# Cross-attention and quantised feed-forward on eight cores: products for the row maxima of two batches started twice, with a new order of work on every engine

**Profile.** One profiled execution on the slowest core, in us unless ns is written; L12 is line 12 of the kernel. 1 busy time (PEld: TensorE's weight loads), 2 busy tenths in 40 slices (PEclk: granted clock), 3 DMA queues, 4 the chain that ended last, 5 costly groups with the idle time before them and its releaser, 6 DMA issues.

```text
span 254.0 us, 6045 instructions; the slowest of 8 cores (250.1 to 254.0 us)
## 1 busy us (share of the span) xinstructions
PE 208.5 (82%) x1504; PEld 99.2 (39%) x1504; DVE 187.2 (74%) x347; ACT 164.0 (65%) x285; POOL 92.3 (36%) x79
## 2 busy tenths in 40 slices
PE   0744795889798875969999798999999889999864
PEld 0231141322222221324543222455645778756631
DVE  2488979876999898699998999756633987625541
ACT  0059404356898986688999676686686378634960
POOL 8300025340633994099122799001523400420000
PEclk9996579559999998699999999999999999999999
DMA  6977793256756499320673000032003213133111
GB/s 121 289 218 201 209 185 93 58 132 146 251 140 170 159 256 227 115 87 25 236 219 114 3 1 1 14 87 72 3 12 96 67 49 99 43 88 98 45 43 41
DMA packets 23345, 28.66 MB, mean 113 GB/s; under 512 B 2416, under 2 KB 17296, under 8 KB 23312
## 3 DMA queue, kind: packets, MB, share of 16 engines
q1 hardware_dynamic: 23312, 28.28, 40.5%
HBM read 15.52 MB, written 1.05 MB: 65 GB/s over the span
## 4 chain that ended last, share of the span: by engine, by line
PE 48%; DVE 20%; issue 16%; ACT 5%; DMA 4%; SPq 4%; DVEq 1%; POOL 1%; ACTq 0%; POOLq 0%
PE ring L578 10%; PE ring L526 9%; PE ring L539 8%; PE ring L502 8%; DVE maxima L1492 7%; PE ring L631 3%; PE ring L481 3%; PE ring L609 2%; DMA c_in<-in_ctx 2%; DMA stacks<-part 2%; SPq L316 2%; PE ring L587 2%; DVE xn L1541 1%; SPq L303 1%; ACT q_head L1160 1%
## 5 line engine op out<-in xcount | busy, mean ns | idle before, releaser
L1071 ACT ACTIVATE probs<-ring 128x512 f32<-128x512 f32 x128 | 72.3, 600 | 27.1 <-PE ring L526 25.9
L1492 DVE TENSOR_REDUCE maxima<-ring 128x1 bf16<-128x512 f32 x128 | 81.6, 680 | 9.3 <-PE ring L502 8.7
L502 PE MATMUL ring<-part,q_head 128*128 128x512 bf16 x128 | 53.1, 431 | 13.0 <-DVE maxima L1492 6.3
L526 PE MATMUL ring<-stacks 97*128 97x512 bf16 x128 | 51.0, 401 | 8.7 <-DVE maxima L1492 4.0
L539 PE MATMUL ring<-probs,v_ext 128*17 128x512 f32 x256 | 35.0, 620 | 0.6 <-ACT probs L1071 0.3
L502 PEld LDWEIGHTS ring<-part,q_head 128*128 128x128 bf16 x128 | 12.9, 102 | 48.1 <-issue 45.9
L526 PEld LDWEIGHTS ring<-stacks 97*128 97x128 bf16 x128 | 12.7, 99 | 36.2 <-issue 34.1
L1897 POOL TENSOR_TENSOR stage_b<-stage_b,c_in 128x512 f32<-128x512 f32 x8 | 10.2, 1286 | 26.2 <-DVE c_in L1595 26.2
L578 PE MATMUL ring<-xqT,wg 128*128 128x128 bf16 x256 | 18.7, 219 | 0.2 <-issue 0.2
L1897 POOL TENSOR_TENSOR stage_a<-stage_a,c_in 128x512 f32<-128x512 f32 x8 | 10.2, 1281 | 23.2 <-DVE c_in L1595 23.2
L1595 DVE SCALAR_TENSOR_TENSOR c_in<-c_in,ring 128x512 f32<-128x512 f32 x16 | 10.7, 682 | 10.0 <-PE ring L578 8.9
(11 more groups left out here) (116 smaller groups left out, 340.3 us busy)
## 6 DMA issues: line engine op xcount, KB each, us to landing
stacks<-part SPq DMA_DIRECT2D x48, 128.0 KB, 2.5
stage_a<-in_wg_t SPq DMA_DIRECT2D x8, 512.0 KB, 8.6
stage_b<-in_wu_t SPq DMA_DIRECT2D x8, 512.0 KB, 5.4
stage_a<-in_wd_t SPq DMA_DIRECT2D x8, 512.0 KB, 5.1
stage_b<-stage_b SPq DMA_DIRECT2D x32, 64.0 KB
stage_a<-stage_a SPq DMA_DIRECT2D x32, 64.0 KB
x_in<-in_x SPq DMA_DIRECT2D x4, 256.0 KB, 6.3
c_in<-in_ctx SPq DMA_DIRECT2D x4, 256.0 KB, 4.3
```

Source lines behind the costliest of these rows:

```text
L502: end(f"s{n}", b, pe.matmul(bank(f"s{n}", b)[:, :], q_head[:, h, 128 * c:128 * (c + 1)], part0[:, 1 + b % 2, :], start=True, stop=True))
L526: end(f"e{n}", b, pe.matmul(bank(f"e{n}", b)[:, :], k_stack[b % 2][0:STACK + 1, h, 128 * c:128 * (c + 1)], q_stack[b % 2][0:STACK + 1, h, ...
L1071: free(f"e{n}", b, act.activation(probs[:, n % 8, :], bank(f"e{n}", b)[:, :], ACT.Exp, scale=SCALE))
L1492: free(f"s{n}", b, dve.reduce_max(maxima[:, b % 2, c, h:h + 1], bank(f"s{n}", b)[:, :], AXX))
```

**Starting point.**

| what | value |
|---|---|
| time, median of 3 runs | 255.68 us (255.44 to 255.95) |
| the profiled execution, its own time | 255.55 us |
| its span on the slowest core | 254.0 us |
| span of the eight cores | 250.1 to 254.0 us |
| TensorE matmuls busy | 208.5 us (82%) |
| VectorE busy | 187.2 us (74%) |
| ScalarE busy | 164.0 us (65%) |
| GpSimd busy | 92.3 us (36%) |
| chain that ended last, TensorE / VectorE / issue | 48% / 20% / 16% |

**Task.**

```
x = x + xattn(layernorm(x), ctx)       # x, ctx: [32, 128, 512]
x = x + ffn(layernorm(x))

xattn: q = Wq x + bq; k = Wk c + bk; v = Wv c + bv   # 8 heads of 16 channels
       q, k = rope(q), rope(k)                        # on 8 of the 16 channels
       probs = softmax(q . k / sqrt(16))              # 512 x 512 for each head
       out = Wo (probs . v) + bo
ffn:   gate, up = bitlinear(x, w_gate), bitlinear(x, w_up)      # 512 -> 2048
       out = bitlinear(hadamard(silu(gate) * up), w_down)       # 2048 -> 512
bitlinear: 8-bit absmax quantisation of the rows, ternary weights
```

**Change tried.** In batches 0 and 1 every product for the maxima is preceded by one over the first 256 of its 512 columns, into the same bank with the same operands; the full product then overwrites it. Nothing reads the first result. These are 64 further matmuls. All engines get new lists, and the ring new banks. Batch 0's two subtractions of the split (`rest`, `third`) go from VectorE to GpSimd. The first x is loaded ahead of the first constants, and the first two contexts ahead of most of the other loads; the weight pieces are loaded in another order among the masks and stacks. TensorE runs the maxima products of batch 0 with fewer other products between them, and those of batch 1 in strict turns with the scores of batch 0. Scaling and clipping of weight pieces is divided otherwise among VectorE, ScalarE and GpSimd. At the end the first store is issued ahead of batch 3's regrouping. All transfers are still issued by SyncE.

```diff
+TWICE = (0, 1)
+TWICE_COLS = 256
...
-                end(f"s{n}", b, pe.matmul(bank(f"s{n}", b)[:, :], q_head[:, h, 128 * c:128 * (c + 1)],
-                                          part0[:, 1 + b % 2, :], start=True, stop=True))
+                q, k = q_head[:, h, 128 * c:128 * (c + 1)], part0[:, 1 + b % 2, :]
+                if b in TWICE:
+                    pe.matmul(bank(f"s{n}", b)[:, 0:TWICE_COLS], q, k[:, 0:TWICE_COLS], start=True, stop=True)
+                end(f"s{n}", b, pe.matmul(bank(f"s{n}", b)[:, :], q, k, start=True, stop=True))
...
 # SyncE, the beginning of its list
+            load_x(0)
             load_consts(0)
-            load_x(0)
+            load_c(0)
             load_consts(1)
-            load_c(0)
+            load_c(1)
             load_x(1)
-            load_c(1)
+            load_consts(2)
+            load_x(2)
+            for n in range(0, 3):
+                load_weight_sp(0, n)
             load_x(3)
-            load_x(2)
-            load_consts(2)
-            for n in range(0, 3):
-                load_weight(0, n)
...
 # TensorE, the beginning of its list
-            score_max(0, 0)
             bias_product()
-            score_max(0, 1)
+            for n in range(0, 6):
+                score_max(0, n)
             project(1, "q")
-            for n in range(2, 15):
-                score_max(0, n)
-            project(3, "k")
-            score_max(0, 15)
-            project_v(3)
-            score_max(0, 16)
-            max_transpose(0, 0)
-            for n in range(17, 20):
+            for n in range(6, 8):
                 score_max(0, n)
             project(2, "k")
-            score_max(0, 20)
+            project_v(2)
+            score_max(0, 8)
+            project(3, "k")
+            score_max(0, 9)
             project(2, "q")
-            for n in range(21, 28):
+            for n in range(10, 32):
                 score_max(0, n)
-            project_v(2)
-            for n in range(28, 32):
-                score_max(0, n)
-            for n in range(0, 2):
-                scores(0, n)
+            max_transpose(0, 0)
+            project_v(3)
             max_transpose(0, 1)
+            project(3, "q")
+            score_max(1, 0)
+            scores(0, 0)
+            score_max(1, 1)
+            scores(0, 1)
...
```

More of the change, by code:

```diff
@@ L371, in _ @@
[L371 to L376, removed]
+            stack_part(0, 2, 1)
+            stack_part(0, 2, 0)
+            for n in range(5, 8):
+                load_weight_sp(0, n)
+            mask(1, 1)
+            mask(1, 6)
+            mask(1, 4)
+            mask(1, 0)
+            mask(1, 5)
+            mask(1, 7)
+            mask(1, 3)
+            mask(1, 2)
@@ L393, in _ @@
[L393 to L400, removed]
+            for n in range(0, 2):
+                load_weight_sp(1, n)
+            for n in range(1, 3):
+                stack_part(1, n, 0)
+            mask(2, 0)
+            stack_max(0, 1)
+            for n in range(0, 3):
+                stack_part(1, n, 1)
@@ L401, in _ @@
+            for n in range(2, 5):
+                load_weight_sp(1, n)
+            for n in range(1, 4):
+                mask(2, n)
+            stack_max(1, 0)
+            load_weight_sp(1, 5)
+            mask(2, 4)
+            shift(3)
+            mask(2, 5)
+            for n in range(6, 8):
+                load_weight_sp(1, n)
+            mask(2, 6)
+            load_weight_sp(2, 0)
             mask(2, 7)
             stack_part(2, 0, 0)
-            load_weight(1, 6)
             stack_max(1, 1)
-            load_weight(1, 7)
+            load_weight_sp(2, 1)
@@ L417, in _ @@
+            stack_part(2, 2, 0)
+            load_weight_sp(2, 5)
             mask(3, 3)
             stack_max(2, 0)
[L419 to L423, removed]
+            mask(3, 4)
+            load_weight_sp(2, 6)
+            mask(3, 5)
+            load_weight_sp(2, 7)
+            stack_part(3, 1, 1)
             mask(3, 6)
-            load_weight(2, 6)
+            stack_part(3, 1, 0)
@@ L426, in _ @@
             stack_part(3, 0, 1)
-            load_weight(2, 7)
-            stack_part(3, 2, 1)
-            stack_part(3, 1, 0)
+            mask(3, 7)
+            stack_part(3, 0, 0)
             stack_max(2, 1)
[L431 to L435, removed]
+            for n in range(0, 2):
+                stack_part(3, 2, n)
+            for n in range(0, 2):
+                stack_max(3, n)
@@ L436, in _ @@
             regroup(0, 3)
             regroup(0, 1)
-            stack_max(3, 1)
+            regroup(0, 0)
             regroup(0, 2)
-            for n in range(0, 2):
-                regroup(n, 0)
+            regroup(1, 0)
             for n in range(2, 4):
@@ L448, in _ @@
             regroup(2, 1)
-            for n in range(0, 4):
+            store(0)
+            for n in range(0, 2):
                 regroup(3, n)
-            for n in range(0, 4):
+            regroup(3, 3)
+            regroup(3, 2)
+            for n in range(1, 4):
                 store(n)
@@ L764, in _ @@
             scores(1, 11)
+            for n in range(10, 12):
+                score_max(2, n)
+            scores(1, 12)
             score_max(2, 12)
-            for n in range(12, 14):
-                scores(1, n)
+            scores(1, 13)
             score_max(2, 13)
@@ new lines, in _ @@
+            scores(1, 26)
+            weigh(1, 5)
+            scores(1, 27)
+            score_max(2, 23)
+            scores(1, 28)
+            score_max(2, 24)
+            scores(1, 29)
+            score_max(2, 25)
+            scores(1, 30)
+            weigh(1, 6)
+            scores(1, 31)
+            gate_rows(0)
+            for n in range(26, 28):
+                score_max(2, n)
+            xq_transpose(0)
+            score_max(2, 28)
+            weigh(1, 7)
+            score_max(2, 29)
@@ new lines, in _ @@
+            scores(2, 21)
+            weigh(2, 4)
+            scores(2, 22)
+            score_max(3, 14)
+            gate_up(0, "up", 2, 0)
+            score_max(3, 15)
+            scores(2, 23)
+            gate_up(0, "up", 2, 1)
+            scores(2, 24)
+            score_max(3, 16)
+            weigh(2, 5)
+            scores(2, 25)
+            max_transpose(3, 0)
+            scores(2, 26)
+            score_max(3, 17)
+            scores(2, 27)
+            score_max(3, 18)
+            scores(2, 28)
@@ new lines, in _ @@
+            scores(3, 8)
+            gate_up(1, "gate", 1, 0)
+            scores(3, 9)
+            max_transpose(3, 1)
+            scores(3, 10)
+            gate_up(1, "gate", 1, 1)
+            scores(3, 11)
+            weigh(3, 1)
+            gate_up(1, "up", 1, 0)
+            scores(3, 12)
+            attn_out(2)
+            scores(3, 13)
+            gate_up(1, "up", 1, 1)
+            scores(3, 14)
+            gate_up(1, "gate", 3, 1)
+            scores(3, 15)
+            gate_up(1, "up", 2, 1)
@@ L978, in _ @@
             scores(3, 30)
-            gate_up(2, "up", 2, 0)
-            scores(3, 31)
+            gate_up(2, "gate", 2, 0)
+            hadamard_blocks(0, 0)
+            scores(3, 31)
+            hadamard_blocks(0, 3)
+            gate_up(2, "gate", 2, 1)
+            for n in range(1, 3):
+                hadamard_blocks(0, n)
+            gate_up(2, "up", 2, 0)
+            gate_up(2, "gate", 1, 0)
+            gate_up(2, "up", 2, 1)
+            weigh(3, 7)
+            gate_up(2, "gate", 1, 1)
@@ L991, in _ @@
-            hadamard_blocks(0, 1)
+            attn_out(3)
+            y_transpose(0, 1)
+            hadamard_blocks(1, 0)
+            down(0, 0)
+            hadamard_blocks(1, 3)
+            down(0, 1)
+            hadamard_blocks(1, 1)
+            down(0, 2)
             hadamard_tiles(2)
-            hadamard_blocks(1, 3)
-            hadamard_blocks(1, 1)
-            hadamard_blocks(1, 0)
-            hadamard_blocks(1, 2)
+            down(0, 3)
             xq_transpose(3)
             gate_rows(3)
-            for n in range(0, 2):
-                y_transpose(0, n)
@@ L1032, in _ @@
-            for n in range(1, 4):
-                down(1, n)
-            for n in range(2, 4):
-                hadamard_blocks(3, n)
-            y_transpose(2, 1)
-            y_transpose(2, 0)
-            for n in range(0, 2):
-                hadamard_blocks(3, n)
-            for n in range(0, 4):
+            hadamard_blocks(1, 2)
+            gate_up(3, "gate", 0, 0)
+            gate_up(3, "gate", 3, 0)
+            gate_up(3, "gate", 0, 1)
+            gate_up(3, "gate", 1, 0)
+            gate_up(3, "up", 0, 0)
@@ new lines, in _ @@
+            hadamard_blocks(2, 3)
+            hadamard_blocks(2, 1)
+            hadamard_rows(3, 3)
+            hadamard_blocks(2, 2)
+            hadamard_blocks(2, 0)
+            hadamard_rows(3, 2)
+            for n in range(0, 4):
+                down(1, n)
+            y_transpose(2, 0)
```

(263 more changed lines are left out.)

915 lines of the change are left out of this document (345 added, 570 removed), and 52 rows, old and new, of the table RING.

**Predicted.** The prediction took TensorE to bound the late stages and VectorE to be left on the early path; 255.7 - 1.2 (subtractions) - 0.5 (new orders) = 254.0 us, with a range of 250.8 to 257.6 us.

**After the run.** Faster: a run takes 2.9% less time than it did.

The changed kernel took 247.86 us (median of 4 runs, 246.67 to 249.37), the kernel before, run beside it, 255.56 us. The ratio is 0.9708 with a 95% interval of 0.9682 to 0.9735: 2.9% faster. The prediction was 254.0 us with a range down to 250.8 us, so the direction was right and the size was not. In some executions the cores of one half of the chip run at a lower granted clock and take longer; the ratios leave such executions out, the medians given beside them do not.

A forecast was written before the change was run, and what follows sets the result against it.

The forecast's parts named there:

- Step 1: Late stages: TensorE bounds them, busy 24.2 of 25 us from 175 to 200 us; the end moves as early stages shorten.
- Step 2: Batches 0 and 1: added half-width products fill TensorE's gaps waiting for VectorE, and a busier TensorE should keep its upper clock.
- Step 3: From 25 to 100 us: 9.4 us of clock and 6.1 plus 9.2 us idle cover 12.5 us of added products.
- The 9.4 us of clock: TensorE work saved at full clock: 5.7 us from 25 to 50 us and 3.7 us from 50 to 75 us.
- The rival that was held strongest: Clock drops as before, about half of batch 1's 6 us lands before TensorE-bound stages: 258.5 us; slower had chance 0.34.
- Step 4: Batch 0: VectorE loses 2.4 us of subtractions, 1.2 us of it counted as gained since GpSimd does them later.
- Step 5: All engines' new orders: 0.5 us gained, from the earlier first loads.

**Why the kernel became 7.7 us faster where 1.7 us were predicted.**

**The main cause: the new orders, not the second pass.** With the new orders and banks alone, without any second pass, the kernel took 247.34 us (ratio 0.9702, 0.9653 to 0.9751); with both it took 247.86 us (0.9708, 0.9682 to 0.9735). With the second pass alone on the old orders it took 254.27 us (0.9973, 0.9949 to 0.9996). The new orders, which bring new banks with them, take away idle time of TensorE: on the median core 45.6 us fell to 37.1 us, while its busy time changed little (205.6 and 206.6 us) and the span went from 251.6 to 243.6 us. By stretches the fall is 5.3 us between 12 and 50 us, 3.5 between 75 and 100 us and 1.7 between 100 and 150 us; behind 150 us 0.9 us is given back (medians of stretches don't add up to the median of the sums).

**Step 1: TensorE bounds the late stages, and the end moves by what the early ones lose.** Right as far as the end goes. From the last product of the last attention output to the start of the last final step the kernel before needs 50.0 us and the new orders 49.6 to 52.4 us on the four cores looked at; no gain lies there. From 175 to 200 us TensorE is busy 24.0 us of 25 in the changed kernel, as before with 24.2.

**Step 2: the second pass keeps the clock up.** The clock part was right from 25 to 50 us: on the new orders the median core's granted clock there is 0.72 without the pass and 1.00 with it. From 50 us on the new orders hold 1.00 without any pass, where the kernel before has 0.91, 0.96 and 0.93 in the three stretches up to 125 us; there the clock went up with fewer stops of TensorE and no pass. The Trainium skill, page "TensorE: Matmul & The Clock Gate", section "Part 1: The HAM clock gate", says that the gate follows how busy TensorE has been; the traces agree by the count of its work, with 85 matmuls from 25 to 50 us at 1.00 with the pass and 60 at 0.68 without it. The busy time alone would not show this (18.0 and 20.6 us), since the same product is busy for longer at the lower clock: in the kernel before, 8 maxima products took 3.51 us at 0.50 and 7 took 2.64 us at 1.00.

**Step 3: clock and idle time pay for the added products.** The 9.4 us of clock were counted as stock for the additions and not as a gain, and the net of the pass was put at 0. That agrees with what it brought: nothing that can be seen on the new orders (ratios 0.9702 without and 0.9708 with it) and 0.7 us on the old ones. The size of the additions was too small: an added product was busy for 0.28 us in the changed kernel and all 64 for 17.9 us, where 0.19 to 0.22 us and 12.5 us had been counted. It did not reach the time, because VectorE sets the pace from 25 to 50 us, as the prediction said: it is busy 22.4 us of 25 at a TensorE clock of 0.68 and 22.6 us at 1.00, with 40 instructions either way, and a faster TensorE only waits longer for banks. The rival that was held strongest, a clock that drops as before and a time of 258.5 us, lay outside the stated range, and its own terms add up to 258.7 us. Without the pass the clock did drop from 12 to 50 us, and the kernel took 247.34 us.

**Step 4: the two subtractions moved to GpSimd gain 1.2 us.** Not contradicted: with them back on VectorE the ratio is 0.9761 (0.9703 to 0.9819) in place of 0.9708 (0.9682 to 0.9735), 1.4 us more. TensorE's idle time from 12 to 25 us rose from 3.3 to 6.6 us. The intervals overlap, so the size is uncertain.

**Step 5: the new orders gain 0.5 us, from the earlier first loads.** This is the step that failed. The new orders gained (1 - 0.9702) x 255.1 = 7.6 us, the subtractions included, so about 6 us where 0.5 us was counted. The reason given is wrong too: with the old order of the first loads in the new kernel without the pass the time was 246.47 us (0.9628, 0.9581 to 0.9676), not slower. What went wrong is how the idle time was read. The 9.2 us that TensorE idles from 50 to 100 us were counted as room for added products. They were in part waits that another order takes away: from 75 to 100 us 5.8 us fell to 2.4 us with no product added (from 50 to 75 us it stayed at 3.2 us). That the gain would go past the lower end of the range was foreseen by no term.

**What in the orders does it.** The largest single piece that was priced is how VectorE's list meets those of TensorE and GpSimd. VectorE takes the row maxima of each score tile out of one of the eight PSUM banks, and only then can TensorE use that bank again. In the kernel before, batch 0's residual, centring and quantisation stand with one maximum between each two steps. VectorE's work there, from 91 to 101 us on the slowest core (count, busy us, mean ns):

```profile
L1492 DVE TENSOR_REDUCE maxima<-ring 128x1 bf16<-128x512 f32 x6 | 3.9, 682 | 0.3 <-issue 0.3
L1541 DVE TENSOR_SCALAR xn<-x_in,mv 128x512 f32<-128x512 f32 x1 | 2.2, 2170 | 0.0
L254 DVE TENSOR_SCALAR wg<-wg 128x1024 bf16<-128x1024 int16 x1 | 1.0, 1042 | 0.0
```

VectorE is busy 9.2 us from 90 to 100 us, but reads only 6 maxima in 10 us, and TensorE, whose list waits for them, does 2.6 us of work from 95 to 100 us; then its clock is at 0.50 for 5 us. The columns are length, busy us of TensorE's matmuls, its weight loads, VectorE, ScalarE and GpSimd, then granted clock, DMA share and GB/s:

```profile
90.00:95.00 5.00, 3.87 (x17) 1.14 (x17) 4.90 (x8) 4.33 (x8) 4.90 (x5) 1.00 0.97 256
95.00:100.00 5.00, 2.60 (x14) 0.61 (x13) 4.33 (x7) 4.20 (x9) 2.65 (x2) 0.94 1.02 213
100.00:105.00 5.00, 4.53 (x18) 1.28 (x19) 3.90 (x10) 2.42 (x5) 0.00 (x0) 0.50 0.80 231
```

The longest single wait of TensorE there is this one, and it ends with the maximum that VectorE starts at 99.64 us, behind the 2.17 us subtraction and a 0.69 us reduction:

```profile
PE ring L526 <- DVE maxima L1492: 2.3, 1, 2.3
```

The new orders have 8 maxima in 10 us around the beginning of the same block (one core, from 87.5 us), and TensorE works on (slowest core):

```profile
L1506 DVE TENSOR_REDUCE maxima<-ring 128x1 bf16<-128x512 f32 x8 | 5.1, 686 | 0.0
```

```profile
90.00:95.00 5.00, 4.15 (x27) 1.12 (x25) 4.78 (x10) 4.92 (x12) 5.00 (x5) 1.00 0.89 254
95.00:100.00 5.00, 4.89 (x32) 1.50 (x25) 4.50 (x9) 4.91 (x8) 5.00 (x6) 1.00 0.52 167
100.00:105.00 5.00, 4.53 (x29) 1.23 (x26) 4.79 (x11) 5.00 (x12) 3.70 (x3) 1.00 0.32 115
```

With that block alone put back early and dense in the new lists, without the second pass, the kernel took 258.41 us (1.0103), slower than the kernel before. 5.7 us of that was one wait through three engines: VectorE waited 6.8 us for a 0.55 us result that stood behind 7.95 us of weight rounding in GpSimd's list, and TensorE waited up to 8.3 us for VectorE. With that result moved forward the time was 252.55 us (0.9881, 0.9809 to 0.9953): 4.6 us are the price of the dense block itself. The Trainium skill, page "PSUM — Partial Sum Buffer", section "Engine vs sequencer instructions", has the queues of these engines as strict FIFO and matmuls as starting in program order; the 6.8 us and 8.3 us waits agree. The kernel before has no such wait. Its GpSimd stands idle until VectorE has the input of that result, and computes it at once, ahead of the rounding:

```profile
95.99 0.55 POOL L1879 TENSOR_TENSOR rs<-ve,half_neg 128x1 f32<-128x1 f32 x1 [1.09 <-DVE ve L1533]
```

So of the two prices only the 4.6 us bear on the kernel before, and the 5.7 us are no part of the 7.7.

**What stays open.** The shares don't add up to a clean division. New orders up to 50 us with the old rest took 256.19 us (1.0042), and up to 110 us 255.68 us (0.9995): the early part joined to the old rest brings nothing to the slowest core, since the joint makes new waits (TensorE idle 5.2 us from 100 to 125 us against 1.5 us) and the clock falls with them (0.83 in that stretch against 1.00). The other way round, old orders first and new ones behind, was not tried. Nor was the block spread out in the old orders tried, whose TensorE list asks for its result early, nor the new orders in the old banks. In the kernel before, one step of the block took 2.17 us where it takes 0.48 us in its other uses (last section); how much of the block's price there is this one slow instruction and how much the density is not measured. So it is shown that the gain is in the orders and banks, that within them spreading the block out is worth 4.6 us (by the ratios, with wide intervals), and that the pass and the first loads bring none of it that can be seen. How the rest of the 7.6 us divides is not settled.

**What to carry to other kernels.**

Where several engines run fixed lists and hand banks round, look for the stretches in which an engine is fully busy and yet frees nothing the next one needs: its busy share looks perfect and the wait shows up elsewhere. Small results that another engine waits for (here 0.55 us on GpSimd) belong ahead of that engine's bulk work, or need as much other work in the reader's list as the bulk takes. Before paying for a higher clock, check which engine sets the pace in the stretch where the clock is low; here 1.00 in place of 0.68 bought nothing. Where TensorE is the busiest engine a low clock can cost time: behind a stop of 2.4 us in the kernel before it worked at 0.50 for 5 us and was busy 4.5 us of them, VectorE 3.9 and ScalarE 2.4 us. And a change that rewrites every list can't be costed by its named parts: its uncertainty belongs in the range.

**What the runs showed of the hardware.**

The same VectorE subtraction, 128x512 in float32, takes 0.48 us in three of its four uses in the kernel before and 2.17 us in the fourth, on every core (min, median and max in ns, then the first and last start):

```profile
L1541 DVE TENSOR_SCALAR xn<-x_in,mv x4: 477/483/2170, 96.8 to 204.4; 128x512 f32<-128x512 f32 x4
```

Its timeline beside GpSimd's (start, us) on the slowest core:

```profile
96.51 2.13 POOL L241 TENSOR_TENSOR rope_c<-rope_a,part 128x1024 f32<-128x1024 f32 x1
...
96.75 2.17 DVE L1541 TENSOR_SCALAR xn<-x_in,mv 128x512 f32<-128x512 f32 x1
```

It started 0.24 us behind a GpSimd subtraction of 2.13 us and ended 0.28 us after it, so it stood, or crawled, nearly all that time. The Trainium skill, page "SBUF — State Buffer", section "SBUF: two separate sides", describes a port pair that GpSimd's instructions and some of VectorE's lock for a whole instruction, so that the one that starts later blocks; the trace agrees, with 2.17 us against 0.48. In the new orders the same instruction took 0.59 to 1.06 us. No run measured what this alone is worth.
